# A mixture-of-experts stage in two phases, with the weighted sum over the experts taken by TensorE in PSUM

## The edit

The stage is split in two. First all eight batches are projected, and the logits and means of squares of all 32 tiles are gathered in one PSUM bank; one chain then makes all 256 gates per token row at once. In the second phase each tile has two expert matmuls: VectorE scales the first four experts in one 128x512 instruction and folds them in two additions into one 128x128 block, and ScalarE scales the other four in four 128x128 instructions. TensorE then sums, in one PSUM bank per batch, the residual (four 128x128 matmuls that have the identity as the moving operand), ScalarE's four parts and VectorE's one part (five 128x512 matmuls with the identity as weights). ScalarE copies the sum to SBUF and it is stored.

Removed lines are left out (they stand in the kernel above), as is the chain of small instructions that makes the gates, which is the same but for its size.

```diff
@@ -2342,157 +2342,186 @@
             def take(n):
                 off[0] += n
+                assert off[0] <= 16384
                 return arena[:, off[0] - n:off[0]]
             two = lambda n=T: take(2 * n).rearrange("p (r n) -> p r n", r=2)
...
+            sq = two()
+            logit, gate = take(TILES * E3), take(TILES * E3)
+            inv, top, den = take(TILES), take(TILES), take(TILES)
+            rows_out = two()
+            EH = E3 // 2
+            by_dve = two(EH * D)
+            pairs = two(2 * D)
+            left = take(2 * T).rearrange("p (r t d) -> p r t d", r=2, t=TPB)
+            right = take(2 * EH * T).rearrange("p (r e t d) -> p r e t d", r=2, e=EH, t=TPB)
             experts = work[:, 0:E3 * D]
             gate_weights = work[:, E3 * D:E3 * D + E3]
...
+            LG, MS = PS[2][:, 0:TILES * E3], PS[2][:, TILES * E3:TILES * E3 + TILES]
+            g3 = lambda buf: buf.rearrange("p (t e) -> p t e", e=E3)
             def pe_prog(pe):
                 def project(b):
...
+                    if b >= 2:
+                        pe.wait_ge(s("x2"), b - 1)
+                    pe.matmul(PS[b % 2][:], Wo[:], cols(oT_all, b), start=True, stop=True).then_inc(s("z"), 1)
                 def gates(b):
                     pe.wait_ge(s("x2"), b + 1)
+                    if b == 0:
+                        pe.wait_ge(s("weights"), 2)
+                    for t in range(b * TPB, (b + 1) * TPB):
+                        last = pe.matmul(LG[:, t * E3:(t + 1) * E3], xn[:, t * P:(t + 1) * P], gate_weights, start=True, stop=True)
                     pe.wait_ge(s("sq"), b + 1)
...
+                    for t in range(TPB):
+                        last = pe.matmul(MS[:, b * TPB + t:b * TPB + t + 1], sq[:, b % 2, t * P:(t + 1) * P], ones_mean[:, 0:1], start=True, stop=True)
+                    last.then_inc(s("logits"), 1)
+                def apply(t):
+                    if t >= 2:
+                        pe.wait_ge(s("by_dve"), t - 1)
+                    pe.matmul(PS[4 + t % 2][:], xn[:, t * P:(t + 1) * P], experts[:, 0:EH * D], start=True, stop=True).then_inc(s("applied_left"), 1)
+                    if t >= 2:
+                        pe.wait_ge(s("right"), t - 1)
+                    pe.matmul(PS[6 + t % 2][:], xn[:, t * P:(t + 1) * P], experts[:, EH * D:], start=True, stop=True).then_inc(s("applied_right"), 1)
+                def total(b):
                     if b >= 2:
...
+                        pe.wait_ge(s("rows_out"), b - 1)
+                    pe.wait_ge(s("total"), b + 1)
                     for t in range(TPB):
...
+                        pe.matmul(PS[b % 2][:, t * P:(t + 1) * P], xT[:, b * T + t * P:b * T + (t + 1) * P], ident, start=(t == 0), stop=False)
+                def add_right(b):
+                    pe.wait_ge(s("right"), TPB * (b + 1))
+                    for e in range(EH):
+                        last = pe.matmul(PS[b % 2][:], ident, right[:, b % 2, e].rearrange("p t d -> p (t d)"), start=False, stop=False)
+                    last.then_inc(s("right_added"), 1)
+                def add_left(b):
+                    pe.wait_ge(s("left"), TPB * (b + 1))
+                    pe.matmul(PS[b % 2][:], ident, left[:, b % 2].rearrange("p t d -> p (t d)"), start=False, stop=True).then_inc(s("summed"), 1)
                 project(0)
...
                 for b in range(B):
...
                     if b + 1 < B:
                         project(b + 1)
...
+                    gates(b)
+                for t in range(TILES + TPB):
+                    b, j = divmod(t, TPB)
+                    if t < TILES:
+                        apply(t)
+                    if b >= 1 and j == 0:
+                        total(b - 1)
+                    if b >= 1 and j == 1:
+                        add_right(b - 1)
+                    if b >= 1 and j == 2:
+                        add_left(b - 1)
             def act_prog(act):
...
                 for b in range(B):
                     act.wait_ge(s("x2"), b + 1)
                     if b >= 2:
                         act.wait_ge(s("logits"), b - 1)
                     act.activation(sq[:, b % 2, :], cols(xn, b), ACT.Square).then_inc(s("sq"), 1)
...
+                act.wait_ge(s("logits"), B)
+                act.activation(inv, MS, ACT.Sqrt, bias=eps_r3[:]).then_inc(s("dev"), 1)
+                act.wait_ge(s("shifted"), 1)
+                act.activation(gate, logit, ACT.Exp).then_inc(s("exp"), 1)
+                act.wait_ge(s("gate"), 1)
+                def scale_right(t):
+                    b, j = divmod(t, TPB)
+                    act.wait_ge(s("applied_right"), t + 1)
+                    if b >= 2 and j == 0:
+                        act.wait_ge(s("right_added"), b - 1)
+                    for e in range(EH):
+                        last = act.activation(right[:, b % 2, e, j, :], PS[6 + t % 2][:, e * D:(e + 1) * D], ACT.Copy,
+                                              scale=gate[:, t * E3 + EH + e:t * E3 + EH + e + 1])
+                    last.then_inc(s("right"), 1)
+                def copy_out(b):
+                    act.wait_ge(s("summed"), b + 1)
                     if b >= 2:
...
+                        act.wait_ge(s(f"out_stored{b % 2}"), 16 * (b // 2))
+                    act.activation(rows_out[:, b % 2, :], PS[b % 2][:], ACT.Copy).then_inc(s("rows_out"), 1)
+                for t in range(TILES + TPB):
+                    b, j = divmod(t, TPB)
+                    if t < TILES:
+                        scale_right(t)
+                    if b >= 1 and j == 3:
+                        copy_out(b - 1)
             def dve_prog(dve):
...
                 gamma = vec["L3_ffn_gamma2"]
...
+                dve.tensor_scalar(experts, We[:].rearrange("p e d -> p (e d)"), gamma, None, ALU.mult).then_inc(s("weights"), 1)
                 dve.tensor_scalar(gate_weights, Wg[:], gamma, None, ALU.mult).then_inc(s("weights"), 1)
...
+                for b in range(B):
                     dve.wait_ge(s("z"), b + 1)
...
+                    dve.scalar_tensor_tensor(cols(xn, b), PS[b % 2][:], vec["L3_ffn_bo"], cols(xn, b), ALU.add, ALU.add).then_inc(s("x2"), 1)
+                def total(b):
                     dve.wait_ge(s("x2"), b + 1)
...
+                    dve.tensor_tensor(cols(xT, b), cols(xT, b), cols(xn, b), ALU.add).then_inc(s("total"), 1)
+                spread = lambda t: t.unsqueeze(2).broadcast_to([P, TILES, E3])
+                total(0)
...
+                def scale_left(t):
+                    dve.wait_ge(s("applied_left"), t + 1)
+                    if t >= 2:
+                        dve.wait_ge(s("pairs"), t - 1)
+                    dve.tensor_tensor(by_dve[:, t % 2, :].rearrange("p (e d) -> p e d", d=D), PS[4 + t % 2][:].rearrange("p (e d) -> p e d", d=D),
+                                      gate[:, t * E3:t * E3 + EH].unsqueeze(2).broadcast_to([P, EH, D]), ALU.mult).then_inc(s("by_dve"), 1)
+                def fold(t):
+                    dve.wait_ge(s("by_dve"), t + 1)
+                    if t >= 2:
+                        dve.wait_ge(s("left"), t - 1)
+                    dve.tensor_tensor(pairs[:, t % 2, :], by_dve[:, t % 2, 0:2 * D], by_dve[:, t % 2, 2 * D:4 * D], ALU.add).then_inc(s("pairs"), 1)
+                def fold_pairs(t):
+                    b, j = divmod(t, TPB)
+                    dve.wait_ge(s("pairs"), t + 1)
+                    if b >= 2 and j == 0:
+                        dve.wait_ge(s("summed"), b - 1)
+                    dve.tensor_tensor(left[:, b % 2, j, :], pairs[:, t % 2, 0:D], pairs[:, t % 2, D:2 * D], ALU.add).then_inc(s("left"), 1)
+                for t in range(TILES + 1):
+                    if t < TILES:
+                        scale_left(t)
+                    if t >= 1:
+                        fold_pairs(t - 1)
+                    if t < TILES:
+                        fold(t)
+                    if t % TPB == 2 and t // TPB + 1 < B:
+                        total(t // TPB + 1)
             def sp_prog(sp):
                 for b in range(B):
...
+                    sp.wait_ge(s("rows_out"), b + 1)
+                    sp.dma_start(out[b].rearrange("(t p) d -> p t d", p=P), rows_out[:, b % 2, :].rearrange("p (t d) -> p t d", d=D)).then_inc(s(f"out_stored{b % 2}"), 16)
+                for r in range(2):
+                    sp.wait_ge(s(f"out_stored{r}"), 16 * (B // 2))
             stage(pe_prog, act_prog, dve_prog, None, sp_prog)
         post()
```

More of the change, by code:

```diff
@@ L2351, in post @@
+            inv, top, den = take(TILES), take(TILES), take(TILES)
[5 more added lines that the diff above has]
+            right = take(2 * EH * T).rearrange("p (r e t d) -> p r e t d", r=2, e=EH, t=TPB)
             experts = work[:, 0:E3 * D]
             gate_weights = work[:, E3 * D:E3 * D + E3]
-            product = lambda b, pair, i, j: ((b * 2 + pair) * 2 + i) * 2 + j
+            LG, MS = PS[2][:, 0:TILES * E3], PS[2][:, TILES * E3:TILES * E3 + TILES]
```

(89 more changed lines are left out.)

## What the kernel has to compute

```python
x = x + (out @ Wo + bo)
h2 = gamma * x * rsqrt(mean(x * x) + EPS)
gate = softmax(h2 @ Wg + bg, axis=-1)                     # 8 gates per token
combined = einsum('btd,edf,bte->btf', h2, We, gate)       # We: 8 x 128 x 128
return x + combined
```

## The kernel as it stood

| what | value |
|---|---|
| median of three runs | 1211.38 us (1210.48 to 1212.21) |
| the profiled execution, its own time | 1215.61 us |
| its span | 1213.8 us |
| first instruction of the last stage | 1097.37 us |
| busy over the whole span | PE 965.4, DVE 760.8, ACT 426.3 us |
| from 1130 to 1145 us, busy of 15 us | PE 12.31, DVE 13.35, ACT 5.96 us |
| DVE scale-and-add, L2479, all 256 | 69.2 us busy, 343 ns mean |
| PE expert matmuls, L2386, 128 records | 68.4 us busy, 671 ns mean |

### Its profile

One profiled execution on the slowest core, in us unless ns is written; L12 is line 12 of the kernel. 1 busy time (PEld: TensorE's weight loads), 2 busy tenths in 40 slices (PEclk: granted clock), 3 DMA queues, 4 the chain that ended last, 5 costly groups with the idle time before them and its releaser, 6 DMA issues.

```text
span 1213.8 us, 18888 instructions
## 1 busy us (share of the span) xinstructions
PE 965.4 (80%) x5466; PEld 700.9 (58%) x5466; DVE 760.8 (63%) x1966; ACT 426.3 (35%) x817; POOL 446.0 (37%) x483
## 2 busy tenths in 40 slices
PE   7837687699798577777794598998586999998886
PEld 5613333698788254455462456997353888885343
DVE  2974424454454688888435235776456888886887
ACT  4421223466465244545242133332121233223232
POOL 2277777100630677720002701221621666650000
PEclk9858899799899578878597598999667999998999
DMA  9975651477786111100240801111100000000000
GB/s 295 283 210 155 209 171 52 146 219 203 200 239 191 40 48 51 51 22 1 64 144 18 260 1 29 54 54 43 46 21 0 1 1 1 1 1 9 18 18 26
DMA packets 166653, 109.17 MB, mean 90 GB/s; under 512 B 13153, under 2 KB 154817, under 8 KB 166578
## 3 DMA queue, kind: packets, MB, share of 16 engines
q1 hardware_dynamic: 155042, 85.64, 24.7%
q0 software_dynamic: 10592, 21.48, 6.2%
q10 hardware_dynamic: 944, 1.14, 0.3%
HBM read 56.71 MB, written 51.51 MB: 89 GB/s over the span
## 4 chain that ended last, share of the span: by engine, by line
PE 52%; DVE 25%; DMA 8%; issue 7%; ACT 5%; POOL 1%; SPq 1%; DVEq 0%; ACTq 0%; POOLq 0%
PE psum L1244 6%; PE psum L1255 6%; PE psum L2158 5%; DVE arena L2479 4%; PE psum L2178 4%; DMA work<-Xs 4%; PE psum L947 3%; PE psum L1234 3%; PE psum L937 3%; PE psum L940 2%; DMA arena<-kernel_pad 2%; DVE work L1649 2%; PE psum L2146 2%; PE psum L2386 2%; PE psum L1258 1%
## 5 line engine op out<-in xcount | busy, mean ns | idle before, releaser
L1120 POOL DMA_INDIRECT xtok<-Ys,place x128 | 129.9, 1015 | 178.9 <-SPq L1217 87.8
L906 POOL DMA_INDIRECT Xs<-xtok,place x128 | 127.2, 994 | 83.9 <-DVE place L796 45.8
L1180 DVE COPY xn<-arena 128x256 f32 x192 | 46.0, 295 | 80.9 <-issue 80.9
L2386 PE MATMUL psum<-work,xn 128*128 128x512 f32 x128 | 68.4, 671 | 16.3 <-DVEq L2483 16.3
L1284 ACT ACTIVATE work<-psum 128x512 f32<-128x512 f32 (+1 forms) x104 | 49.3, 474 | 85.5 <-PE psum L1255 43.3
L1234 PE MATMUL psum<-cst,work 128*128 128x128 f32 x296 | 55.7, 298 | 21.2 <-DMA work<-Xs 20.2
L2479 DVE SCALAR_TENSOR_TENSOR arena<-psum,arena 128x128 f32<-128x128 f32 x256 | 69.2, 343 | 4.7 <-DVE arena L2479 4.1
L1244 PE MATMUL psum<-work,xn 128*128 128x128 f32 x512 | 70.4, 282 | 1.6 <-ACT xn L1290 1.1
L2132 POOL TENSOR_TENSOR arena<-arena 128x640 f32<-128x640 f32 x32 | 40.5, 1284 | 84.7 <-ACT arena L2215 84.7
L1255 PE MATMUL psum<-xn,work 128*128 128x128 f32 x512 | 67.6, 275 | 0.0
L2137 POOL TENSOR_TENSOR arena<-arena 128x896 f32<-128x896 f32 x32 | 60.1, 1898 | 18.2 <-PE psum L2178 12.4
(11 more groups left out here) (406 smaller groups left out, 2217.6 us busy)
## 6 DMA issues: line engine op xcount, KB each, us to landing
Xs<-arena SPq DMA_DIRECT2D x32, 512.0 KB, 6.1
work<-Xs SPq DMA_DIRECT2D x64, 256.0 KB, 2.9
Ys<-work SPq DMA_DIRECT2D x64, 256.0 KB, 2.3
arena<-kernel_pad SPq DMA_DIRECT2D x8, 1024.0 KB, 6.8
Xs<-xtok,place POOLq DMA_INDIRECT x160, 2.3
Xs<-arena SPq DMA_DIRECT2D x10, 256.0 KB, 4.7
work<-Xs SPq DMA_DIRECT2D x40, 64.0 KB, 1.8
Ys<-work SPq DMA_DIRECT2D x40, 64.0 KB, 1.5
```

Source lines behind the costliest of these rows:

```text
L906: pool.indirect_dma_start(out=Xs0[h], out_offset=bass.IndirectOffsetOnAxis(ap=place0[k][:, t:t + 1], axis=0), in_=xtok[:, t, :], in_offset ...
L1120: pool.indirect_dma_start(out=got0[:, t % RING0, k, :], out_offset=None, in_=Ys0[t // TH], in_offset=bass.IndirectOffsetOnAxis(ap=place0[k ...
L2386: pe.matmul(PS[4 + n % 4][:], cols(xn, b)[:, t * P:(t + 1) * P], experts[:, 4 * D * i:4 * D * (i + 1)], start=True, stop=True).then_inc(s( ...
```

## Measured

Change in run time: +2.0%.

| | median | lowest to highest | runs |
|---|---|---|---|
| before | 1211.80 us | 1210.48 to 1216.30 | 4 |
| with the change | 1236.66 us | 1232.02 to 1241.04 | 4 |

The change makes the kernel slower by 2.0%: the ratio is 1.020, 95% interval 1.0168 to 1.0232.

The account below looks back on a forecast made before the run. The prediction took TensorE to bound the last stage: 97 us for the second phase, 30 for the first, 1.5 start, 2 wait and 3.5 end make 134 us instead of 116, so 1229 us, range 1216 to 1243.

Parts of the forecast that it names:

- VectorE's chain goes, TensorE gets the sums.: Last stage: VectorE's scale-and-add chain (13.3 us a batch) goes, leaving it 7 to 8 us, ScalarE about 5; TensorE sums.
- 0.87 us for a matmul of 512 columns, 12.2 us a batch, 97 us for eight.: Second phase on TensorE: experts 7.0 us, identity sums 4.3 and 128-column matmuls 0.9 a batch, all on the path.
- The first phase takes 30 us, between 21 us at full clock and 41 us at half.: Projections and gate matmuls of eight batches, ahead of the second phase and hidden under nothing: 30 us taken.
- 30 + 1.5 us: First phase of the last stage: 30 us for its eight batches, plus 1.5 us for the start.
- a cold start that warms up: First phase: starts cold, first reason given for taking 30 us between 21 and 41 us.
- Tiny matmuls: First phase: holds mostly tiny matmuls, second reason given for taking 30 us between 21 and 41 us.
- 2 us in which TensorE waits for the gate chain.: Between the phases: the single softmax chain takes about 4.5 us, two tiles of matmuls under it, so TensorE waits 2 us.
- 3.5 us for the last copy and store.: End of the last stage: the last copy and store add 3.5 us.
- The identity matmuls may cost half.: Second phase, strongest way to the other side: 17 us less; with a full-clock first phase, 9 us less, 1203 us.

## Review

### Why the prediction was right, and which terms were off

The main cause of the slower kernel (1236.66 us against 1211.80 us) is that TensorE became the bound of the last stage, with work put on its path in two places. That stage, from its first matmul to the end of the span, took 140.2 us where it had taken 116.4 us. One place is the weighted sum, done as 72 matmuls against the identity: with VectorE summing as before and the two phases kept, the stage took 124.9 us instead of the change's 140.2 us, so the sums on TensorE cost 15.3 us. The other is the first phase, gathered ahead of everything and run at half clock: with 128-column gate matmuls in the change it ran at full clock and the stage took 124.1 us, so the clock cost 16.1 us. The two overlap with what the split gives back, and taken one after another the steps add up: the kernel before with 128-column gate matmuls took 116.1 us in this stage, the two phases alone with such gates 110.3 us (5.8 less), the sums on TensorE make that 124.1 us (13.8 more), and the 8- and 1-column gate matmuls with their half clock 140.2 us (16.1 more). Each is one profile; by the medians of whole executions the sums with narrow gates cost 18.7 us instead of 15.3, and the clock 16.9 us instead of 16.1.

- **"VectorE's chain goes, TensorE gets the sums."** Right. In the second phase TensorE waited 0.3 us for another engine, ScalarE and VectorE waited 51 and 47 us for it. With three of the five 512-column sums of each batch left out the period of a batch fell from 12.05 to 9.48 us, 0.86 us for each matmul. The work left to VectorE was priced a little high, which changed nothing: its instructions of the second phase were 6.2 us a batch (49.3 us over eight) where 7 to 8 were forecast; ScalarE's were 5.2 us where 5 were.
- **"0.87 us for a matmul of 512 columns, 12.2 us a batch, 97 us for eight."** Right in size: the period was 12.05 us, so 96.4 us for eight. The second phase took 100.2 us to its last sum, because its first matmuls still ran at half clock for about 6 us, some 3 us that the sum had not.
- **"The first phase takes 30 us, between 21 us at full clock and 41 us at half."** This term was mis-sized. The phase took 36.7 us with its start, where the prediction had 30 + 1.5 us. The two bounds were good: with wide gates the whole phase took 21.5 us, and at half clock a batch took 5.1 us. What failed is the reason behind the middle value. The prediction had a cold start that warms up; in fact the stage began at full clock, and fell to 0.50 about 5 us later without any gap in the busy time, and stayed there to the end of the phase. Tiny matmuls, which the prediction named second, were the cause: with 128 columns in each the clock stayed at 1.00. The range was too wide to test this step: with 21 us in its place the sum gives some 1220 us, with 41 us some 1240 us, and both lie inside it.
- **"2 us in which TensorE waits for the gate chain."** Did not happen at half clock: the expert matmuls of the first two tiles took 6.4 us, most of them at half clock, and covered the chain of 4.5 us. The wait was there, 1.85 us, in the run with wide gates. It needs the full clock that the first phase did not have.
- **"3.5 us for the last copy and store."** Measured 1230.2 - 1226.9 = 3.3 us.
- **"The identity matmuls may cost half."** They did not: 594 and 592 ns a record, as the projection's 592 ns.

The sum was 134 us for the stage against 140.2 us measured; the terms that missed are the first phase (36.7 us against 31.5, 5.2 us more) and the slow start of the second (3 us more), less the wait that was not there (2 us). The time of the kernel, 1236.7 us against 1229 us, was inside the range.

The Trainium skill, "Trainium Kernel Development and Optimization", Best Practices, warns against judging TensorE by the busy share of its matmuls. This case agrees: 36.66 of 36.70 us busy in a phase that 21.5 us were enough for. The busy share of the weight loads, which that page names as a better sign, did not flag the phase either: it was 81% in both (29.73 of 36.70 us and 17.34 of 21.50 us). The Trainium skill, "TensorE: Matmul & The Clock Gate", Part 1, What's actually happening, says that the clock is set by how busy TensorE has been recently. If that is read as the profile's busy share, the trace does not agree (fully busy, clock 0.50 for some 37 us), and the measurement decides.

### What to carry to other kernels

Before work is moved from a busy VectorE to TensorE, add up TensorE's columns per batch as they will be: here its share of the expert work went from 7.6 us a batch (worked out from eight matmuls of 0.87 us and 0.6 us for four transposes) to 12.05 us, while VectorE's own way needed 10.24 us once the gate chain was out of it. When small matmuls are gathered into a phase of their own, look at the granted clock of that phase, not at the busy share; the same small matmuls strewn between wide ones had cost 0.3 us of the stage. And take a change with several parts apart: one part of this one (the split, with its clock kept up) took the stage from 116.1 to 110.3 us, a gain that the others buried.

### What the runs showed of the hardware

- Gate matmuls of 8 and 1 columns and gate matmuls of 128 columns took almost the same time at full clock, 0.21 and 0.22 us each with their weight load: in the run with wide gates, eight of them took 1.8 us of each 2.65 us batch of the first phase, against 1.7 us for the narrow ones in the kernel before. So 120 columns more were free, and with them the clock stayed at 1.00 where it had stood at 0.50.
- Widening did not help against real gaps. In the kernel before with wide gates the granted clock was 0.57 over 4 us at the start of the stage, after TensorE had been idle for half of the 4 us ahead; with narrow gates it fell to 0.50 there too:

```profile
1088.00:1092.00 4.00, 1.94 (x10) 0.88 (x8) 1.89 (x5) 0.60 (x1) 0.00 (x0) 1.00 0.00 0
1092.00:1096.00 4.00, 2.81 (x13) 2.85 (x14) 1.11 (x2) 1.91 (x2) 0.00 (x0) 0.57 0.00 0
```

- The Trainium skill, "TensorE: Matmul & The Clock Gate", Part 4, says that the full clock does not engage for transposes, which do not count as busy in the same way. The attention ahead of this stage ran at a granted clock of 1.00, though 568 of its 616 TensorE records from 1000 to 1080 us are 128x128 transposes (520 of them at L2158 and L2178). The other 48 are projections with 384 columns, so this shows that the clock holds at full with mostly transposes, not with transposes alone. The windows view of the kernel before:

```profile
1000.00:1040.00 40.00, 38.21 (x309) 34.32 (x308) 33.15 (x36) 12.42 (x27) 25.43 (x17) 1.00 0.00 1
```

- The start of the last stage moved by up to 7.4 us between profiles whose code ahead of it was the same. What moves it was not looked into.
